# Grouped cross-attention: a fifth pair of query tiles takes three fp32r products, and the last key block is projected and turned later

## The edit

Three constants of the second loop and one step of the plan. Pair 4 joins the pairs with three fp32r products (seven of the eight groups; the last group takes all pairs whole). Key block 5 is projected in step 14 instead of step 12 and scaled on GpSimd in step 15 instead of 14. The turned keys 2 and 3 go from step 0, behind the first scores of the group, to step 1, behind the second. Turned keys 0 and 1 stay in step 14, and stand ahead of key block 5 in that step's list.

```diff
@@ attention_plan
         elif c < 2:
             late[NQT - 2].append(("ktr", c, 1))
         else:
-            early[0].append(("ktr", c, 0))
+            early[1].append(("ktr", c, 0))
@@ build
         A5 = attention(NKV, True, OwnSems(sem, "a5", True), a["wq2"], a["wkv2"], a["wo2"],
-                       12, 12, 4, (12, 1, 4, 8), (7, 9, 10, 10, 11, 12), XCh, XCl, cols5, wk5,
-                       (0, 1, 2, 3), 6 * NKV - 4, 4)
+                       12, 12, 4, (12, 1, 4, 8), (7, 9, 10, 10, 11, 14), XCh, XCl, cols5, wk5,
+                       (0, 1, 2, 3, 4), 6 * NKV - 4, 4)
@@ attn_pool, body
                         for j in range(A.n_kv):
-                            if (9, 11, 12, 12, 13, 14)[j] == t:
+                            if (9, 11, 12, 12, 13, 15)[j] == t:
                                 rms_keys(kind, g + 1, j)
```

## The computation

```python
x = x + _L1_xattn_ref(_layernorm(x, axis=-1), ctx_4096, Wq, Wk, Wv, Wo, q_norm_w, k_norm_w)

kv = jnp.concatenate([context, latents], axis=1)
q = (latents @ Wq).reshape(bsz, q_len, HEADS, HEAD_DIM).transpose(0, 2, 1, 3)
k = (kv @ Wk).reshape(bsz, kv_len, KV_HEADS, HEAD_DIM).transpose(0, 2, 1, 3)
v = (kv @ Wv).reshape(bsz, kv_len, KV_HEADS, HEAD_DIM).transpose(0, 2, 1, 3)
q = rms_norm(q, q_norm_w)
k = rms_norm(k, k_norm_w)
...
scores = jnp.einsum('bhgqd,bhkd->bhgqk', qg, k) * scale
probs = jax.nn.softmax(scores.astype(jnp.float32), axis=-1).astype(q.dtype)
out = jnp.einsum('bhgqk,bhkd->bhgqd', probs, v)
...
return out @ Wo
```

## Baseline

| | |
|---|---|
| time, median of 3 runs | 1478.12 us (1473.66 to 1479.04) |
| the profiled execution, time / span | 1476.71 / 1474.9 us |
| TensorE busy, whole span | 1388.8 us (94%) |
| VectorE, ScalarE, GpSimd busy | 73%, 47%, 58% |
| TensorE busy from 1000 to 1323 us (four groups of A5) | 321.42 of 323 us, at a granted clock of 1.00 |
| VectorE busy in the same stretch | 228.40 us |
| maximum over one tile of scores (L1148) | 943 ns mean |

### One profiled run, no edit

The page is one execution under the profiler, slowest core; times in us unless marked ns, Lnnn a source line. Parts: engine busy times, 40 slices in busy tenths (PEclk is TensorE's granted clock), DMA queues, the critical chain, the costliest instruction groups (busy, mean ns, idle before and its releaser), DMA issues.

```text
span 1474.9 us, 26885 instructions
## 1 busy us (share of the span) xinstructions
PE 1388.8 (94%) x8098; PEld 1206.3 (82%) x8098; DVE 1073.5 (73%) x1920; ACT 695.6 (47%) x1391; POOL 851.1 (58%) x871
## 2 busy tenths in 40 slices
PE   6887799799999999999999999999999999999987
PEld 5555697688888888888878888989898989889875
DVE  7687785587878878788865676776767676767654
ACT  3884563444544545455533544444445353544321
POOL 3922363677756676676554674747466574747350
PEclk9999899999999999999999999999999999999998
DMA  4100352587877778787961665564747474655670
GB/s 163 51 2 15 115 190 74 159 270 246 267 220 246 242 239 260 226 268 223 300 194 54 215 205 175 180 212 138 253 129 249 142 238 146 213 164 188 190 229 29
DMA packets 200464, 269.88 MB, mean 183 GB/s; under 512 B 12594, under 2 KB 144050, under 8 KB 199890
## 3 DMA queue, kind: packets, MB, share of 16 engines
q1 hardware_dynamic: 200402, 269.12, 57.0%
HBM read 167.36 MB, written 101.71 MB: 182 GB/s over the span
## 4 chain that ended last, share of the span: by engine, by line
PE 71%; DVE 8%; issue 8%; ACT 5%; POOL 4%; DMA 3%; SPq 0%; POOLq 0%; ACTq 0%; DVEq 0%
PE bank L775 18%; PE bank L776 17%; PE bank L777 17%; PE bank L920 9%; PE bank L2058 3%; DMA moved<-PR 2%; ACT P L1737 2%; PE bank L2088 1%; PE bank L885 1%; POOL PR L1325 1%; POOL WQh L1258 1%; DVE negm L1156 1%; PE bank L1967 1%; DVE negm L1148 1%; DMA WOraw<-in_wo 1%
## 5 line engine op out<-in xcount | busy, mean ns | idle before, releaser
L1325 POOL TENSOR_SCALAR PR<-PR,lrec 128x768 f32<-128x768 f32 x256 | 243.4, 951 | 314.4 <-DVE lrec L1161 313.8
L1169 DVE STREAM_TRANSPOSE PT<-PD 128x768 f32<-128x768 f32 x256 | 248.0, 969 | 21.5 <-DMA PD<-moved 19.4
L1040 ACT ACTIVATE PR<-bank,nmx,qsc 128x768 f32<-128x768 f32 x128 | 127.0, 992 | 242.6 <-DVE nmx L1153 222.4
L1044 ACT ACTIVATE PR<-bank,negm 128x768 f32<-128x768 f32 x128 | 115.5, 902 | 194.8 <-DVE negm L1156 191.4
L920 PE MATMUL bank<-PT,V 128*128 128x256 f32 x780 | 187.1, 391 | 6.9 <-issue 6.6
L775 PE MATMUL bank<-KTh,qTh 128*128 128x512 f32 (+1 forms) x512 | 181.7, 355 | 9.8 <-ACT PR L1040 4.2
L776 PE MATMUL bank<-KTl,qTh 128*128 128x512 f32 (+1 forms) x512 | 173.1, 338 | 0.0
L777 PE MATMUL bank<-KTh,qTl 128*128 128x512 f32 (+1 forms) x512 | 172.5, 337 | 0.0
L920 PEld LDWEIGHTS bank<-PT,V 128*128 128x128 f32 x780 | 149.1, 197 | 27.4 <-issue 7.8
L1156 DVE TENSOR_REDUCE negm<-bank 128x1 f32<-128x768 f32 x128 | 120.9, 945 | 23.7 <-PE bank L777 21.6
L1211 DVE TENSOR_TENSOR PTl<-PT,PTh 128x1536 fp32r<-128x1536 f32 x63 | 129.5, 2056 | 0.9 <-ACT PTh L1059 0.3
(11 more groups left out here) (272 smaller groups left out, 3664.4 us busy)
## 6 DMA issues: line engine op xcount, KB each, us to landing
moved<-PR SPq DMA_DIRECT2D x256, 384.0 KB, 3.0
PD<-moved SPq DMA_DIRECT2D x256, 384.0 KB, 3.6
WQraw<-in_wq SPq DMA_DIRECT2D x64, 256.0 KB, 3.8
WOraw<-in_wo SPq DMA_DIRECT2D x64, 256.0 KB, 4.1
WKVraw<-in_wkv SPq DMA_DIRECT2D x16, 512.0 KB, 5.0
GUraw<-in_gu SPq DMA_DIRECT2D x8, 896.0 KB, 5.1
WDraw<-in_wd SPq DMA_DIRECT2D x7, 512.0 KB, 3.3
C2raw<-in_ctx SPq DMA_DIRECT2D x1, 2048.0 KB, 11.1
```

What stands on the lines that cost most here:

```text
L1040: act.activation(dst, src, ACT.Exp, bias=nmx[:, t % 4:t % 4 + 1], scale=qsc[:, h % 2, qt:qt + 1], accum_out=lsum[:, t % 4:t % 4 + 1]).then ...
L1044: act.activation(dst, src, ACT.Exp, bias=negm[:, t % 4:t % 4 + 1], accum_out=lsum[:, t % 4:t % 4 + 1]).then_inc(s.exp_done, 1)
L1169: v.transpose(dst.rearrange("p k (c j) -> p c k j", c=4), PD[:, t % 4, :].rearrange("p (c k i) -> p c k i", c=4, i=32))\
L1325: pool.tensor_scalar(PR[:, t % 4, :], PR[:, t % 4, :], lrec[:, t % 4:t % 4 + 1], 1.0, ALU.mult, ALU.mult).then_inc(s.pn, 1)
```

## On the chip

Change in run time: +2.8%.

The changed kernel takes 1518.51 us (median of 4 runs, 1516.3 to 1522.64) against 1478.58 us before in the same comparison: a ratio of 1.0275, 95% interval 1.0258 to 1.0292, so 40 us slower. The profiled execution took 1516.3 us, with a span of 1514.5 us.

A forecast was written before the change was run, and what follows sets the result against it. TensorE was taken as the limit; the bank wait (plus 28.7 us) less the pair saving (3.7) left 25, small waits minus 2, entry plus 2: plus 25 us, 1503 us. It predicted 1502 us, between 1492 and 1510.

The forecast's parts named there:

- What bounds the kernel: Second loop: TensorE is the limit, busy 321.42 of 323 us, so no wait can be won back later.
- The saving of the split pair: Pair 4: 2.15 instead of 2.68 us, minus 3.7 us over seven groups; extra ScalarE and VectorE work fits idle time.
- The wait for the bank: Step 14, block 5 behind turned keys: TensorE waits for KTl about 4.1 us in each of seven groups, plus 28.7 us.
- The entry of the loop: At the second loop's entry, the same order of banks costs about 2 us more.
- The small waits around steps 0 and 1: Small waits of the kernel before, around step 0, go away: minus 2 us.
- The rivals: In the experiments: the loss comes from the fifth split pair's extra work or block 5's lateness as such; no chance given.
- The change's way to the better time: VectorE's order frees the bank early enough, leaving only cheaper pairs: 1475 us; chance faster by over 0.5% 0.04, within 0.07.

## Review

### Why it came out slower than predicted

**The main cause.** The kernel became 40 us slower (1478.6 to 1518.5 us) because two items of TensorE were placed right behind turned keys whose PSUM bank they need, and that bank is free only after VectorE has written KTl (the low part of those keys), late in its own order. The larger part is key block 5 in step 14: TensorE stood still for 4.05 us in each of seven groups, 28 us, and then ran block 5 in 4.2 to 5.3 instead of 2.87 us, as the granted clock had fallen from 1.00 to 0.50, which is 11 us more. With block 5 put ahead of the turned keys in the same step, and nothing else changed, the kernel took 1496.0 us: 22.5 us of the loss are this one place in a list (and not the whole 39, since another wait, told of below, grew in their stead). The other item is the query projection of step 1, behind turned keys 2 and 3, which waits 0.44 us in a group and 3.7 us at the loop's entry. With KTl of these keys also written ahead of the maximum in step 1, the kernel took 1486.0 us.

**What bounds the kernel.** TensorE was taken to be the limit, and this was right. Before the change it was busy for 321.4 of 323 us in the loop, and each wait of it went straight into the end: what TensorE spends in a group grew by 4.6 us, the distance of the groups by 4.5 us.

**The saving of the split pair.** Right in size, 2.15 against 2.68 us. But the low part on VectorE was taken to fit into idle time, and by itself it does not: with only the fifth pair split, the kernel took 1479.7 us beside 1477.7 us, because in six of the seven groups TensorE then waits 1.3 us for the pair's low part.

**The wait for the bank.** Foreseen, with its cause, at 4.1 us a group; measured 4.05 us. The chain behind it was read correctly from the trace of the kernel before: maximum, scaling, low part, transpose, KTl. The low part's share in it was smaller than its 1.75 us: with pair 4 whole the wait shrank only by 0.76 us, as ScalarE's KTh is ready no earlier.

**The clock, the step that failed.** I priced the wait as standing still and no more, and block 5 behind it as it ran before, at 2.9 us. It starts at 1.2 GHz and is back at 2.4 GHz after 2.7 us in the group shown. This term was missing: 1.3 to 1.6 us in six groups and 2.8 us in one, 11 us of the 16 by which the forecast, 1502 us, fell short of 1518.5 us. That standing still is the reason is shown: with 26 unused matmuls put into the wait the clock stayed at 1.00, block 5 began as late as before, and the kernel took 1507.9 us. The Trainium skill's page "TensorE: Matmul & The Clock Gate", section "What's actually happening", has two levels of the array's clock, 1.2 and 2.4 GHz, set by how busy TensorE has been recently; this trace agrees, with 1.00 ahead of the wait and 0.50 behind it.

**The entry of the loop, mis-sized.** Put at 2 us for the order of the banks, it was 7.1 us, the other 5 of the 16 us. In the first group the query projection of step 1 waits 3.7 us for KTl. In VectorE's order KTl stands behind work that needs the first exponential; this exponential waits for the scale of the queries (`qsc`), which GpSimd computes only after the late block 5 has been scaled. The clock falls here as well. The sums of squares also wait 1.2 us for ScalarE, as block 5 no longer stands ahead of them. TensorE's sums of squares, VectorE, TensorE's projection, and the clock of the stretch behind the wait, in the changed kernel:

```profile
793.35 1.05 PE L885 MATMUL bank<-onecol,sq 128*128 128x1 f32 x8 [1.18 <-ACT sq L1006]
...
803.33 0.21 DVE L1153 TENSOR_SCALAR nmx<-negm,qsc 128x1 f32<-128x1 f32 x1 [1.95 <-POOL qsc L1330]
...
805.87 1.13 DVE L1127 SCALAR_TENSOR_TENSOR KTl<-bank,wk,KTh 128x384 fp32r<-128x384 f32 x2
...
806.63 0.76 PE L775 MATMUL bank<-XCh,WQh 128*128 128x512 f32 x1 [3.71 <-DVE KTl L1127]
```

```profile
806.60:811.50 4.90, 4.87 (x12) 3.88 (x13) 0.40 (x1) 0.47 (x2) 1.27 (x1) 0.54 0.25 80
```

The projection takes 4.9 us there instead of 2.9 us. I had read the entry by its turned keys alone and not followed the scale to the exponential. The late block 5 is the smaller part of it: with block 5 back in step 12 but the turned keys still in step 1, 4.9 of the 7.1 us remained, with a wait for KTl of 2.2 us and the projection at 4.4 us. What the entry costs with only block 5 moved was not measured. Its size also differs between traces: it was 8.9 us with pair 4 whole again and 9.8 us with matmuls put into the wait, which both leave the entry as it is, and there block 5 at the entry took 4.4 and 5.1 instead of 3.0 us.

**The small waits around steps 0 and 1.** I counted on minus 2 us. Steps 0 and 1 did become 0.61 us shorter in a group, but the query projection of step 1 waits 0.44 us for the bank of turned keys 2, so about 1 us came of it. This wait is small here because the long one ahead of it gives VectorE time; once that one is taken away (with block 5 ahead of the turned keys) it grows to 1.85 us, measured in the same way, and that is most of the reason why that kernel took 1496.0 us and not the 1485 us that I expected of it.

**The rivals.** The fifth pair's load on the other engines does not carry the loss: with pair 4 whole again the kernel took 1516.2 us. Block 5 being late does not either: still in step 14, but ahead of the turned keys, it costs a wait of 0.4 us a group (turned keys 1 wait for ScalarE's copy of block 5). The change's way to the better time, that VectorE frees the bank early enough, did not occur: its timeline has no gap between the maximum and KTl.

What stays open: why the clock stayed low for 6.1 us in one group and for about 2.7 us in the one shown, behind waits of the same length; and some 7 us remain in the kernel that took 1486.0 us, most of them at the loop's entry, whose waits were not all taken away.

### What to carry to other kernels

When an item moves in a static order, look at which buffer it will take there and who must have emptied it, not only at whether its inputs are ready: two PSUM banks in turn make each item wait for the reader of the one two places back, and a reader whose instruction stands late in its engine's order makes a short item an expensive neighbour. The Trainium skill's page "Perfetto Trace Analysis", section "Matmul Optimizations", asks for matmuls back to back in batches and for all eight banks to be used; the runs here agree with the first, as filling the wait with matmuls took the kernel from 1518.5 to 1507.9 us, and no run tried more banks. The order of two entries in one step was worth 22 us. A wait of several microseconds on TensorE is to be priced with the slower matmuls behind it, and moving a waiting item shows the next wait, so read both before adding up.

### What the runs showed of the hardware

The fall of the clock was not expected inside a loop in which TensorE is busy for 95% of the time. After waits of 3.8 us (the changed kernel) and 3.1 us (pair 4 whole again) the next matmuls ran at 1.2 GHz, 2.7 and 3.3 us long, and in one group of the changed kernel 6.1 us long. After waits of 1.5 us (block 5 ahead of the turned keys) and 1.3 us (block 5 back in step 12) the granted clock stayed at 1.00. At the loop's entry of this last kernel a wait of 2.2 us, with another of 1.4 us ahead of it, was followed by a projection at a granted clock of 0.61. In the changed kernel's groups standing still for 4.05 us so cost 5.4 us or more. Matmuls whose result nothing uses, put into the wait, took 0.7% off the time.
